# Two routed layers on one core: slot numbers ahead of the z products, base rows transposed behind the next mixing, the last shared down product after the last expert

## The chip, the cores and the metric

One NeuronCore of one Trainium2 chip runs the whole kernel in one launch. The metric is the device time of the launch in microseconds (us); lower is better. Engines are named as in the profile: PE is TensorE (PEld its weight loads), DVE is VectorE, ACT is ScalarE, POOL is GpSimd, SP is SyncE, which here only issues DMAs.

## The reference, cut to what matters

```python
# L0: x is 64 x 32 x 256 (2048 tokens of width 256)
h0 = einsum('bct,bcd->bdt', x, w[subjects]) + b[subjects]        # a 32x32 mixing for each of 64 items
h = relu(h0 @ W1 + b1)
alpha = softmax(h @ W2 + b2)                                      # 8 mixture weights a token
x = x + sum_k alpha_k * (U_k @ (V_k @ h0))                        # K=8, R=64
# L1: c is the conditioned token, 256x256 weights of one of 16 kinds for each item
c = einsum('bsi,bio->bso', x, W[id]) + b[id]
scores = softmax(c @ gate_w.T); topk_w, topk_idx = top_k(scores, 6); topk_w = topk_w / topk_w.sum()
# each expert takes at most 384 tokens, in token order
# 64 experts of hidden width 176: silu(c @ wg.T) * (c @ wu.T) @ wd.T, weighted, added back to the token
y = routed + (silu(c @ sh_gate.T) * (c @ sh_up.T)) @ sh_down.T    # shared expert of width 352
x = x + y
```

## The kernel before, in words

The order on each engine is written out by hand, one function an engine, and semaphores join them. There are four stages.

*Token groups.* Four groups (g = 0 to 3) of 512 tokens, in four tiles of 128. Features lie on the partitions until the conditioned rows. For each group TensorE mixes (`mix`, L898 to L914: products with `bd` into banks 0 and 1, then layer 1 with W1 into banks 2 and 3, then the first of four VT products, `vx`, into bank 4). `group` (L916) goes on with the mixture logits (L921), `vx(1)` and `vx(2)`, the transposes of the split alpha (L930), `vx(3)`, the spreading of alpha over rows (L938, banks 2 and 3 in turn), and the U products of z (L945). VectorE makes z out of spread alpha and VT product (L723) and adds x to give `x1T` (L727). TensorE transposes x1T into banks 4 and 5 (L954), from which ScalarE fills the rows of `base`, the residual to which all else is added; then come the conditioned rows (`cond`, L966), their transposes, the router logits (L980) and the mixing of the next group.

*Choices and slots.* VectorE takes the eight largest logits of each token (L742), their places (L747), makes a one-hot mask for each of six choices (`OH`, L754), sums them over the choices (`M`, L759) and counts (`mc`, L761). TensorE turns M into ranks within each expert (L1008, bank 6). VectorE reads them (`sa`, `sc`, L784, L785). In the next group, behind x1T, `slots_of_choices` (L694 to L699) multiplies OH by the slot number of each expert, sums over the experts and writes `sli`; the last group does it in its own body. POOL then scatters the token rows (`ctok`, 272 floats) to `slot_rows` in HBM, 24 indirect DMAs a group (L493), after a wait for the last group's rows to land.

*Shared expert.* Three chunks (128, 128 and 96 of 352) of gate and up product (`shared_chunk`, L1024), silu on ScalarE, product on VectorE (`shared_hidden`), then the down product (`shared_down`, L1036), for each of the four groups. The first two chunks of group 0 stand before the last ranks, the rest is done while POOL still scatters.

*Experts.* 64 steps. SP loads the rows of an expert once all scatters have landed (L416), TensorE transposes them (L1059), does gate and up (L1091) and, a step behind, down (L1115, L1116). ScalarE and VectorE scale the rows, and POOL adds them to one of two sums in HBM (L510). At the end the sums are loaded and added to `base` (L882).

## Time and profile before

| | |
|---|---|
| median of 3 runs (lowest to highest) | 564.22 us (561.61 to 564.64) |
| the profiled execution | 566.32 us, span 564.6 us |
| TensorE busy | 497.8 us, 88% |
| VectorE busy | 303.7 us, 54% |
| POOL busy | 298.7 us, 53% |
| ScalarE busy | 187.2 us, 33% |
| mean granted TensorE clock | 0.962 |
| DMA | 117.17 MB, mean 208 GB/s |

The span runs from the first to the last instruction; the time of an execution also holds what lies around it. Busy shares average over stages with different limits, so the stages are read apart. In a timeline row the bracket tells how long the engine had stood still before that row and what it was released by. TensorE's matmuls are pipelined and the ends of their records are modelled: a row's length reaches a little into the next one's start, so distances between starts are the surer measure. A float32 product leaves two records.

### The profile page before, as it was taken

What the parts mean: (1) busy time and instruction counts of PE and PEld (TensorE: products, weight loads), DVE (VectorE), ACT (ScalarE), POOL (GpSimd) and SP (SyncE); (2) the same over time, 40 slices, a digit from 0 to 9 for tenths busy, and PEclk for the clock granted to TensorE, in tenths of its full rate; (3) what the DMA queues carried; (4) which work ended last, traced back from release to release, by engine and by line L of the source; (5) the groups of instructions that cost most, each with busy time, mean ns of one, the idle gap of its engine ahead of it and who ended that gap; (6) DMA issues with size and microseconds to landing.
All of it is one profiled execution on the core that took longest, in us unless ns stands there. A gap on an engine that the chain in (4) does not pass through costs nothing.

```text
span 564.6 us, 10609 instructions
## 1 busy us (share of the span) xinstructions
PE 497.8 (88%) x2505; PEld 362.5 (64%) x2505; DVE 303.7 (54%) x817; ACT 187.2 (33%) x398; POOL 298.7 (53%) x249
## 2 busy tenths in 40 slices
PE   1979898998998999589999999999989999999810
PEld 1525535445453555477888988898889788889710
DVE  6732927657468621254545655555566564555425
ACT  0121122222222010043444545554455454445400
POOL 4001004747747667214776776667646665777540
PEclk9969999999999999899999999999999999999975
DMA  5855937948842692258989999999899989965378
GB/s 172 273 154 183 364 125 218 316 135 281 285 150 109 190 336 109 90 156 226 214 206 237 243 231 243 250 256 219 204 243 254 256 205 242 201 117 91 37 177 303
DMA packets 88184, 117.17 MB, mean 208 GB/s; under 512 B 14464, under 2 KB 74288, under 8 KB 88112
## 3 DMA queue, kind: packets, MB, share of 16 engines
q1 hardware_dynamic: 55456, 57.05, 33.0%
q0 software_dynamic: 21840, 30.18, 25.9%
q10 hardware_dynamic: 10816, 28.97, 16.5%
q8 instruction: 47, 0.77, 0.6%
q14 instruction: 25, 0.20, 0.1%
HBM read 78.88 MB, written 39.16 MB: 209 GB/s over the span
## 4 chain that ended last, share of the span: by engine, by line
PE 69%; DVE 13%; issue 6%; DMA 4%; POOL 4%; ACT 1%; SPq 1%; POOLq 1%; DVEq 0%; ACTq 0%
PE bank L1091 27%; PE bank L1116 9%; PE bank L1115 9%; PE bank L945 5%; PE bank L1059 5%; PE bank L895 4%; POOL slot_rows L493 4%; PE bank L966 3%; DVE M L759 2%; DMA slot_rows<-ctok,sli 1%; DVE OH L754 1%; DMA cw<-acc 1%; DVE sil L652 1%; DMA acc<-OH,sids 1%; PE bank L980 1%
## 5 line engine op out<-in xcount | busy, mean ns | idle before, releaser
L493 POOL DMA_INDIRECT slot_rows<-ctok,sli x96 | 95.9, 999 | 84.7 <-DVE sli L699 51.4
L510 POOL DMA_INDIRECT acc<-sil,sids x64 | 97.6, 1524 | 65.7 <-ACT sil L599 32.8
L510 POOL DMA_INDIRECT acc<-OH,sids x63 | 96.1, 1525 | 54.0 <-issue 33.7
L859 DVE TENSOR_TENSOR hh<-sg,bank 48x384 f32<-48x384 f32 x64 | 35.6, 556 | 58.3 <-ACT sg L586 48.0
L599 ACT ACTIVATE sil<-bank,wcol 128x256 f32<-128x256 f32 x64 | 29.6, 473 | 51.7 <-PE bank L1116 50.0
L599 ACT ACTIVATE OH<-bank,wcol 128x256 f32<-128x256 f32 x64 | 29.8, 473 | 50.9 <-PE bank L1116 48.1
L1059 PE MATMUL bank<-ident,cw 128*128 128x128 f32 x276 | 41.6, 277 | 5.0 <-SPq L315 5.0
L584 ACT ACTIVATE sg<-bank 128x384 f32<-128x384 f32 x64 | 31.4, 490 | 35.1 <-PE bank L1091 34.1
L1059 PEld LDWEIGHTS bank<-ident,cw 128*128 128x128 f32 x276 | 34.6, 143 | 11.9 <-issue 5.7
L1024 PE MATMUL bank<-cTs,sgus 128*128 128x512 f32 (+1 forms) x96 | 42.1, 593 | 0.0
L861 DVE TENSOR_TENSOR hh<-sg,bank 128x384 f32<-128x384 f32 x64 | 35.5, 554 | 2.6
L586 ACT ACTIVATE sg<-bank 48x384 f32<-48x384 f32 x64 | 30.8, 482 | 16.6 <-PE bank L1091 15.7
L895 PE MATMUL bank<-h0T,VTs 128*128 128x512 f32 x64 | 33.7, 663 | 0.0
L945 PE MATMUL bank<-z,UTs 128*128 128x512 f32 x64 | 31.1, 630 | 1.4 <-DVE z L723 1.4
L1024 PEld LDWEIGHTS bank<-cTs,sgus 128*128 128x128 f32 (+1 forms) x96 | 17.2, 181 | 21.6 <-issue 21.4
L854 DVE TENSOR_SCALAR OH<-bank,wcol 128x256 f32<-128x256 f32 x32 | 15.5, 483 | 28.0 <-PE bank L1116 27.5
L854 DVE TENSOR_SCALAR sil<-bank,wcol 128x256 f32<-128x256 f32 x32 | 15.5, 483 | 27.8 <-PE bank L1116 27.4
L1091 PE MATMUL bank<-xgT,wb 128*128 128x160 f32 (+3 forms) x144 | 25.8, 331 | 2.8 <-issue 2.8
L1116 PE MATMUL bank<-wt,hh 128*128 128x256 f32 x92 | 27.4, 379 | 0.0
L1091 PEld LDWEIGHTS bank<-xgT,wb 128*128 128x128 f32 (+1 forms) x144 | 22.9, 194 | 4.3 <-issue 4.1
L723 DVE TENSOR_TENSOR z<-spread,bank 128x512 f32<-128x512 f32 x16 | 10.6, 685 | 27.4 <-ACT spread L550 27.4
L576 ACT ACTIVATE sil<-bank 128x512 f32<-128x512 f32 (+1 forms) x12 | 7.1, 595 | 49.0 <-PE bank L1024 49.0
(225 smaller groups left out, 945.7 us busy)
## 6 DMA issues: line engine op xcount, KB each, us to landing
cw<-in_cW SPq DMA_DIRECT2D x64, 256.0 KB, 4.0
cw<-slot_rows SPq DMA_DIRECT2D x94, 136.0 KB
wb<-in_wblk ACTq DMA_DIRECT2D x10, 496.0 KB
slot_rows<-blank SPq DMA_DIRECT2D x72, 68.0 KB
acc<-zrow POOLq DMA_DIRECT2D x2, 2048.0 KB
cw<-acc SPq DMA_DIRECT2D x8, 512.0 KB, 6.1
bd<-in_wblk ACTq DMA_DIRECT2D x8, 496.0 KB
z<-in_wblk ACTq DMA_DIRECT2D x8, 496.0 KB, 4.2
```

Source lines behind the costliest of these rows:

```text
L493: pool.indirect_dma_start(slots_d, bass.IndirectOffsetOnAxis(sli[:, g % 2, k, t:t + 1], 0), ctok[:, g % 2, t, :], None, bounds_check=SLOTS ...
L510: pool.indirect_dma_start(acc[u % 2], bass.IndirectOffsetOnAxis(sids[0:rows, u % SR, j:j + 1], 0), yo[u % UE][0:rows, j, :], None, bounds_ ...
L599: act.activation(yo[u % UE][:, j, :], bank[5 + j][:, 0:D], ACT.Copy, scale=wcol[:, u % SR, j:j + 1]).then_inc(s_ys, 1)
L859: v.tensor_tensor(hh[0:FT, u % 2, 1, :], sg[0:FT, 1, :], bank[4][CU:CU + FT, 0:CAP], ALU.mult).then_inc(s_hh, 1)
L861: v.tensor_tensor(hh[:, u % 2, 0, :], sg[:, 0, :], bank[3][:, 0:CAP], ALU.mult).then_inc(s_hh, 1)
L895: last = mm(bank[4 + o][:, :], VTs[:, c, o * P:(o + 1) * P], h0T[:, c, :], start=c == 0, stop=c == DC - 1)
L945: last = mm(bank[o][:, :], UTs[:, c, o * P:(o + 1) * P], z[:, c, :], start=c == 0, stop=c == KC - 1)
L1024: last = mm(bank[GUB[s_] + a][0:n, :], sgus[:, c, a, lo:lo + n], cTs[:, g, c, :], start=c == 0, stop=c == DC - 1)
L1059: return tr(bank[c][:, j * P:(j + 1) * P], xg[:, u % UE, j, c * P:(c + 1) * P], ident[:, :])
L1091: ins = mm(bank[o][0:m, 0:n], w(b, c), xgT[u % UE][:, c, 0:n], start=c == 0, stop=c == DC - 1)
L1115: mm(o, hh[:, u % 2, 0, j * P:(j + 1) * P], down_first(u % NW), start=True, stop=False)
L1116: return mm(o, hh[:, u % 2, 1, j * P:(j + 1) * P], wt[u % NW], start=False, stop=True)
```

## The change

The transposes of x1T and ScalarE's copies to `base` move behind the next group's mixing and ahead of layer 1; for the last group, behind the first two shared chunks. `cond` takes tiles 0 and 1 together and waits for each half of x1T by itself. `slots_of_choices` is cut in two: `slots_begun` stands in front of the z products of the next group, `slots_summed` between the second and the third. The one-hot masks are held in bf16 (`OHb`, in the memory of `xgT2`) and M is made by three additions in place of a reduction. VectorE's copy of the next group's mixed rows (`mixed`) moves ahead of the search for places. The last VT product is done in two halves, the second after two spreads. In the last group the ranks and slots come ahead of the second and third shared product and of the choice weights. POOL waits for a group's pair (slots and weights) and no longer for the landing of the group before; each group has its own semaphore. The shared down product of the last group goes to the end: one tile ahead of the last expert's down product, three behind it.

```diff
+        ones_and_sums = xgT2[:, :, :, :].rearrange("p a k n -> p (a k n)").bitcast(BF16)
+        OHb = ones_and_sums[:, 0:TOPK * TG * E].rearrange("p (k n) -> p k n", n=TG * E)
+        OHt = ones_and_sums[:, TOPK * TG * E:(TOPK + 3) * TG * E].rearrange("p (k n) -> p k n", n=TG * E)
...
-        GUB = [4, 0, 2]
+        GUB = [0, 2, 4]
+        SDB = [(7, 6), (0, 1)]
...
-            for q in range(2):
-                sp.wait_ge(s_scat[q], 16 * TOPK * TG * G // 2)
+            for g in range(G):
+                sp.wait_ge(s_scat[g], 16 * TOPK * TG)
...
-                if g:
-                    pool.wait_ge(s_scat[(g - 1) % 2], ((g - 1) // 2 + 1) * 16 * TOPK * TG)
-                pool.wait_ge(s_pair, g + 1)
+                pool.wait_ge(s_pair, 2 * (g + 1))
...
+            def base_rows(g):
+                for h in range(2):
+                    act.wait_ge(s_x1p, 2 * g + h + 1)
+                    act.activation(base[:, g * TG + 2 * h:g * TG + 2 * h + 2, :],
+                                   bank[4 + h][:, :].rearrange("p (t d) -> p t d", d=D), ACT.Copy).then_inc(s_base, 1)
+
...
+                if g < G - 1:
+                    mixed(g + 1)
                 act.wait_ge(s_m8, g + 1)
                 act.activation(Lm[:, :, :], Lm[:, :, :], ACT.Exp).then_inc(s_m8e, 1)
                 act.activation(v8m[:, :, :], v8m[:, :, :], ACT.Exp).then_inc(s_m8e, 1)
                 if g < G - 1:
+                    base_rows(g)
                     hidden(g + 1)
 
+            mixed(0)
...
+            def slots_begun():
                 link(v.tensor_tensor(sc[:, :], sc[:, :], sa[:, :], ALU.add))
-                link(v.tensor_tensor(OH[:, :, :], OH[:, :, :], sc[:, :].unsqueeze(1).to_broadcast([P, TOPK, TG * E]), ALU.mult))
...
+            def slots_summed(g):
                 link(v.reduce_sum(slf[:, :, :], OH[:, :, :].rearrange("p k (t e) -> p k t e", e=E), AX.X))
                 v.tensor_copy(sli[:, g % 2, :, :], slf[:, :, :]).then_inc(s_pair, 1)
+
...
+                if g:
+                    slots_begun()
                 for c in range(KC):
+                    if g and c == 2:
+                        slots_summed(g - 1)
...
-                    link(v.reduce_sum(M[:, :], OH[:, :, :].rearrange("p k n -> p n k"), AX.X))
+                    link(v.tensor_tensor(OHt[:, :, :], OHb[:, 0:3, :], OHb[:, 3:6, :], ALU.add))
+                    link(v.tensor_tensor(M[:, :], OHt[:, 0, :], OHt[:, 1, :], ALU.add))
+                    link(v.tensor_tensor(M[:, :], M[:, :], OHt[:, 2, :], ALU.add))
...
-                    shared_hidden(0, 1)
-
-                dve.wait_ge(s_m8e, 2 * g + 2)
...
+                else:
+                    choice_weights(g)
...
-                    slots_of_choices(g)
+                    slots_begun()
+                    slots_summed(g)
+                    shared_hidden(0, 1)
+                    shared_hidden(0, 2)
+                    choice_weights(g)
...
+            def base_rows(g):
+                for h in range(2):
+                    for c in range(DC):
+                        for t in (2 * h, 2 * h + 1):
+                            last = tr(bank[4 + h][:, (t % 2) * D + c * P:(t % 2) * D + (c + 1) * P], x1T[:, c, t * P:(t + 1) * P], ident[:, :])
+                    last.then_inc(s_x1p, 1)
...
-                for c in range(3):
-                    spread_alpha(c)
+                spread_alpha(0)
+                spread_alpha(1)
+                vx_part(KC - 1, 1).then_inc(s_vx, 1)
+                spread_alpha(2)
...
+                def cond(tiles):
+                    for t in tiles:
+                        pe.wait_ge(s_cw[t], 16 * BT * (g + 1))
+                        mm(bank[COND[t]][:, 0:D], ohb[:, g * BG + t * BT:g * BG + (t + 1) * BT, :].rearrange("p b s -> p (b s)"), cb3[:, :],
...
-                pe.wait_ge(s_base, 2 * g + 2)
...
                     mix(g + 1)
+                    base_rows(g)
+                    layer1(g + 1)
                 else:
                     shared_chunk(0, 0)
                     shared_chunk(0, 1)
+                    base_rows(g)
...
             pe.wait_ge(s_flags, 2)
+            pe.wait_ge(s_hs, len(SCH) * (G - 1) + 1)
             pe.sem_inc(s_tick, 1)
             tokens(0, 0)
             tokens(1, 1)
-            pe.wait_ge(s_sb, 2 * G)
+            pe.wait_ge(s_hs, len(SCH) * G)
+            pe.wait_ge(s_sb, 2 * (G - 1))
             all_steps(step)
+            shared_down(G - 1, [0])
             down(E - 1, E - 1)
+            shared_down(G - 1, range(1, TG))
 
```

TensorE, group 1 (the last two thirds of a group): from the transposes of alpha to the conditioned rows. Before, then with the change (L968 is L930, L919 L895, L976 L938, L985 L945, L1002 L966).

```order
L930 MATMUL bank<-identb,als 24x128 x4
L895 MATMUL bank<-h0T,VTs 128x512 x2
L938 MATMUL bank<-alT,sel 128x512 x3
L945 MATMUL bank<-z,UTs 128x512 x2
L938 MATMUL bank<-alT,sel 128x512
L945 MATMUL bank<-z,UTs 128x512 x6
L954 MATMUL bank<-ident,x1T 128x128 x8
L961 MATMUL bank<-cb,ohb 128x256
L966 MATMUL bank<-cw,x1T 32x256 x8
L961 MATMUL bank<-cb,ohb 128x256
L966 MATMUL bank<-cw,x1T 32x256 x8
```

```order
L968 MATMUL bank<-identb,als 24x128 x4
L919 MATMUL bank<-h0T,VTs 128x512
L976 MATMUL bank<-alT,sel 128x512 x2
L919 MATMUL bank<-h0T,VTs 128x512
L976 MATMUL bank<-alT,sel 128x512
L985 MATMUL bank<-z,UTs 128x512 x2
L976 MATMUL bank<-alT,sel 128x512
L985 MATMUL bank<-z,UTs 128x512 x6
L995 MATMUL bank<-cb,ohb 128x256 x2
L1002 MATMUL bank<-cw,x1T 32x256 x16
L995 MATMUL bank<-cb,ohb 128x256
```

The second half of the last VT product stands behind two spreads, and the eight transposes L954 are gone from between the U products and the conditioned rows.

TensorE, where they now are: from the router logits (L1017) over the next mixing (L931) to layer 1 (L948).

```order
L1017 MATMUL bank<-gTs,cTs 128x64 x8
L928 MATMUL bank<-bias,onesb 128x512
L931 MATMUL bank<-bd,x_g 128x128 x4
L928 MATMUL bank<-bias,onesb 128x512
L931 MATMUL bank<-bd,x_g 128x128 x4
L939 MATMUL bank<-ident,x1T 128x128 x8
L948 MATMUL bank<-h0T,W1s 128x512 x4
L919 MATMUL bank<-h0T,VTs 128x512 x2
```

The transposes (L939) stand between the mixing and layer 1.

VectorE, group 1, from the last split of alpha to the first copy to ctok. Before, then with the change (L753 is L723, L757 is L727; OHb is written as xgT, in whose memory it lies).

```order
L719 CAST als<-alr 128x32 [waits vector_chain]
L723 TENSOR_TENSOR z<-spread,bank 128x512 [waits spread_ready,vx_in_psum] x4
L727 TENSOR_TENSOR x1T<-xT_g,bank 128x512 [waits u_in_psum,xT_loaded]
L727 TENSOR_TENSOR x1T<-xT_g,bank 128x512 [waits u_in_psum]
L696 TENSOR_TENSOR sc<-sc,sa 128x256
L697 TENSOR_TENSOR OH<-OH,sc 128x1536 [waits vector_chain]
L698 TENSOR_REDUCE slf<-OH 128x24 [waits vector_chain]
L699 CAST sli<-slf 128x24 [waits vector_chain]
L734 COPY ctok<-bank 128x256 [waits cond_rows_in_psum] x2
```

```order
L745 CAST als<-alr 128x32 [waits vector_chain]
L708 TENSOR_TENSOR sc<-sc,sa 128x256
L709 TENSOR_TENSOR OH<-xgT,sc 128x1536 [waits vector_chain]
L753 TENSOR_TENSOR z<-spread,bank 128x512 [waits spread_ready,vx_in_psum,vector_chain]
L753 TENSOR_TENSOR z<-spread,bank 128x512 [waits spread_ready,vx_in_psum]
L712 TENSOR_REDUCE slf<-OH 128x24
L713 CAST sli<-slf 128x24 [waits vector_chain]
L753 TENSOR_TENSOR z<-spread,bank 128x512 [waits spread_ready,vx_in_psum] x2
L757 TENSOR_TENSOR x1T<-xT_g,bank 128x512 [waits u_in_psum,xT_loaded]
L757 TENSOR_TENSOR x1T<-xT_g,bank 128x512 [waits u_in_psum]
L762 COPY ctok<-bank 128x256 [waits cond_rows_in_psum] x2
```

The product and the sum that give the slots stand before and among the z products, not behind x1T; the wait for landed rows of two groups ago is where it was.

TensorE, end of the shared expert and first row transposes: before, then with the change (L1064 is L1024, L1077 L1036, L1101 L1059).

```order
L1036 MATMUL bank<-sds,hs 128x256 x12
L1024 MATMUL bank<-cTs,sgus 128x512 x4
L1024 MATMUL bank<-cTs,sgus 96x512 x4
L1036 MATMUL bank<-sds,hs 128x256 x12
L326 TENSOR_LOAD facts
L1067 COMPARE_AND_BRANCH
L1059 MATMUL bank<-ident,cw 128x128 x2
```

```order
L1077 MATMUL bank<-sds,hs 128x256 x12
L1064 MATMUL bank<-cTs,sgus 128x512 x4
L1064 MATMUL bank<-cTs,sgus 96x512 x4
L331 TENSOR_LOAD facts
L1109 COMPARE_AND_BRANCH
L1101 MATMUL bank<-ident,cw 128x128 x2
```

The last twelve products L1036 are gone from here; three of them stand ahead of the last expert's down product and nine behind it, at the end of the program.

## Rows read from the trace of the kernel before

**Rows 1.** Page, part 4: the chain of waits, shares of the span by engine
```profile
PE 69%; DVE 13%; issue 6%; DMA 4%; POOL 4%; ACT 1%; SPq 1%; POOLq 1%; DVEq 0%; ACTq 0%
```

**Rows 2.** Windows: length, busy us of five engines, granted clock, DMA share, GB/s
```profile
235.00:240.00 5.00, 2.13 (x9) 1.59 (x9) 0.94 (x4) 0.83 (x2) 0.00 (x0) 0.52 0.41 111
...
350.00:400.00 50.00, 49.53 (x262) 43.52 (x261) 28.35 (x77) 24.64 (x56) 33.56 (x23) 1.00 0.96 231
```

**Rows 3.** Timeline, TensorE, group 1 to 2: start, us, work, [idle before]
```profile
112.62 0.38 PE L938 MATMUL bank<-alT,sel 24*128 24x512 bf16 x1 [0.47 <-ACT spread L550]
113.41 1.98 PE L945 MATMUL bank<-z,UTs 128*128 128x512 f32 x4 [0.41 <-DVE z L723]
...
134.17 3.70 PE L912 MATMUL bank<-h0T,W1s 128*128 128x512 f32 x8 [1.31 <-DVE h0T L621]
...
139.94 0.20 PE L1008 MATMUL bank<-M,tri 128*128 128x64 bf16 x1 [0.35 <-DVE mc L761]
```

**Rows 4.** Timeline, VectorE, same stretch
```profile
112.67 1.28 DVE L723 TENSOR_TENSOR z<-spread,bank 128x512 f32<-128x512 f32 x2 [3.71 <-ACT spread L550]
...
122.15 1.76 DVE L697 TENSOR_TENSOR OH<-OH,sc 128x1536 f32<-128x1536 f32 x1
123.95 1.75 DVE L698 TENSOR_REDUCE slf<-OH 128x24 f32<-128x1536 f32 x1
...
134.03 2.09 DVE L754 TENSOR_TENSOR OH<-iota,i8f 128x256 f32<-128x256 f32 x6
136.16 2.82 DVE L759 TENSOR_REDUCE M<-OH 128x256 bf16<-128x1536 f32 x1
```

**Rows 5.** Timeline, TensorE, last group, shared expert and start of the expert stage
```profile
157.32 1.45 PE L954 MATMUL bank<-ident,x1T 128*128 128x128 f32 x8
...
175.59 0.20 PE L1008 MATMUL bank<-M,tri 128*128 128x64 bf16 x1 [1.76 <-DVE mc L761]
...
218.97 7.03 PE L1024 MATMUL bank<-cTs,sgus 128*128 128x512 f32 x16
227.41 5.46 PE L1036 MATMUL bank<-sds,hs 128*128 128x256 f32 x24 [1.40 <-DVE hs L686]
236.53 1.09 PE L1059 MATMUL bank<-ident,cw 128*128 128x128 f32 x4 [3.67 <-SPq L315]
...
239.84 2.98 PE L1091 MATMUL bank<-xgT,wb 128*128 128x160 f32 x12
...
244.72 1.90 PE L1091 MATMUL bank<-xgT,wb 128*128 128x160 f32 x12 [1.47 <-issue]
```

**Rows 6.** Timeline, VectorE, last group and first expert
```profile
176.64 0.41 DVE L771 TENSOR_REDUCE zs<-Lm 128x4 f32<-128x256 f32 x1
...
180.78 0.41 DVE L784 TENSOR_SCALAR sa<-bank 128x256 f32<-128x256 f32 x1
...
182.02 1.76 DVE L697 TENSOR_TENSOR OH<-OH,sc 128x1536 f32<-128x1536 f32 x1
...
185.60 0.32 DVE L699 CAST sli<-slf 128x24 int32<-128x24 f32 x1
...
237.73 0.56 DVE L833 COPY xgT<-bank 128x384 f32<-128x384 f32 x1 [4.13 <-PE bank L1059]
```

**Rows 7.** Timeline, POOL, the scatters of the last two groups
```profile
163.04 0.98 POOL L493 DMA_INDIRECT slot_rows<-ctok,sli  x1 [5.50 <-DVE sli L699]
...
182.57 2.07 POOL L493 DMA_INDIRECT slot_rows<-ctok,sli  x1 [0.30 <-issue]
...
200.48 0.98 POOL L493 DMA_INDIRECT slot_rows<-ctok,sli  x1 [5.56 <-DMA slot_rows<-ctok,sli]
...
230.05 0.98 POOL L493 DMA_INDIRECT slot_rows<-ctok,sli  x1 [0.30 <-issue]
```

**Rows 8.** Timeline, TensorE and VectorE, end of the kernel
```profile
535.93 0.69 PE L1115 MATMUL bank<-hT,hh 128*128 128x256 f32 x2 [1.05 <-DVE OH L854]
...
546.55 1.22 DVE L882 TENSOR_TENSOR base<-base,cw 128x1024 f32<-128x1024 f32 x1 [7.15 <-DMA cw<-acc]
```

123 lines of the change are left out of this document (62 added, 61 removed).

## Prediction

> **What bounds the kernel now.** I read the views in this order. First the chain of waits by engine [rows 1]: TensorE holds 69% of the span, VectorE 13%, POOL 4%. So a change off TensorE pays only where TensorE stands still. The windows [rows 2] then split the span: in the expert stage TensorE is busy 99% of the time at the full clock (2.4 GHz), although the DMA engines show 0.96; in the window just ahead of it the granted clock is 0.52, near the lower level (1.2 GHz). The idle time is therefore in two other places.
>
> The first is the turn from one token group to the next. TensorE's timeline [rows 3] shows four waits in each period: 1.31 us until VectorE's copy h0T ends, 0.35 for the count mc, 0.47 and 0.41 for the first spread weights and z product. That is 2.54 us, in each of three turns.
>
> The second is the way into the expert stage [rows 5]. Before the ranks of the last group TensorE waits 1.76 us; it ends the last shared chunk (L1024) at 226.00 (218.97 + 7.03), does the last down product, and then waits for the first expert's rows: the first gate product starts at 239.84, that is 13.8 us later. Why the rows are late stands in POOL's rows [rows 7]: the third group's scatters start only at 163.04, after its slot numbers (L696 to L699, which VectorE runs behind x1T); before the last 24 scatters POOL waits 5.56 us for the earlier ones to land; its last one starts at 230.05.
>
> **The change part by part.** All is summed against the profiled execution, 566.3 us with a span of 564.6; the median of the runs shown (564.2) lies 2.1 lower, and my forecast is given for the median.
>
> *Transposes of x1T moved behind the next mixing.* The eight transposes (L954) hold TensorE from 157.32 to 158.60, 1.28 us [rows 5]. They leave the path to the router and go to where TensorE waits 1.31 for h0T. The router and the mixing come 1.28 earlier and layer 1 starts as long after the mixing as now. Gain 1.28 in each turn. The new wait of VT's first product for ScalarE's two base copies costs nothing, since layer 1 (eight records, 3.70 us, [rows 3]) covers them.
>
> *Mask count.* The reduction that makes M takes 2.82 us [rows 4]; in its place stand additions over 768, 256 and 256 columns in bf16. No row shows these. The slow bound is the float rate of the product L697, 1.76 us for 1536 columns [rows 4]: 0.9 + 0.4 + 0.4 = 1.7. The fast bound is half of it, 0.9. I take 1.7, the nearest row of the same operation. h0T's copy now stands ahead of the index search; the mixing ends at 132.86 (134.17 less 1.31, [rows 3]), so the copy can't start before that, and the compares start 0.7 later than now, the count ends 0.4 earlier: about 139.5, where TensorE comes at 139.59 (139.94 less 0.35). So the 0.35 goes, by a margin of 0.1 at the slow bound. Bounds of this term: 0 to 0.35 a turn.
>
> *The last VT product split around the first two spreads.* ScalarE and z then work under its second half: 0.88 of waits goes. In the first group I count nothing for it.
>
> *Slot numbers in front of the z products.* This puts work on VectorE where TensorE waits for it. L696 and L697 (0.4 + 1.76) go into the hole that ends with z, 3.71 us long [rows 4] and now 0.9 shorter: 2.8 for 2.2, margin 0.6. L698 and L699 (1.75 + 0.2) go behind z1. Two U products of 1.8 or so and a spread [rows 3] stand between z0 and the need for z2, which leaves 3.3 us after z1 for 2.0 of slots and 0.7 of z2. I cost it at nothing; if the cover is gone, z is late by what exceeds it. The three turns give 3 x (1.28 + 0.35 + 0.88) = 7.5.
>
> *The last group up to the shared expert.* The router comes 1.28 earlier again; the transposes now fill most of the 1.76 wait. The ranks start 1.8 earlier (175.59 to 173.8). The third chunk must now wait for ScalarE's base copies, about 0.45, so it and all later chunks are 1.35 earlier: the last one ends at 224.65, on a time axis from which the 7.5 is not yet taken.
>
> *The dispatch.* VectorE's work: the ranks are read from 174.15, sa to sli takes 5.1 (180.78 to 185.92, [rows 6]), so 179.3; two products hs bring 180.6; the weights take 1.8 (eight instructions from 176.64, [rows 6]), so the pair is complete at 182.4. POOL: the third group's slots are done 5.0 before x1T's end, at 152.3, plus 0.9 to the first scatter = 153.2; 24 scatters at 1.28 (0.98 and 0.30, [rows 7]) end at 184.0. One scatter took 2.07 instead of 0.98 while L697 ran [rows 6, 7]; I add that 1.1: 185.1. So the last 24, with no landing wait between, are bound by POOL itself and the last starts at 214.7. It was 230.05, from which the first row transposes took 6.5 (236.53, [rows 5]): 221.2 now, the second 223.6 (2.43 behind). TensorE comes there at 224.65, so its own work decides, with 3 us to spare. That is the turn of the bound: the dispatch was last, now TensorE is.
>
> *The last down product at the end.* Out of this place go 5.4 us (24 records, 5.46 [rows 5]). From 224.65: silu and hs take 1.41 (226.00 to 227.41), VectorE's copy of the first rows 0.56 [rows 6], the second's transposes 0.6 at the full clock; the first gate product starts at 227.2, not 239.84: 12.6 earlier. It took 2.98 at the low clock where the next, as wide, took 1.90 [rows 5]: 1.1 more. At the end one tile (1.3) fills a wait of 1.05 before the last expert's down product [rows 8]; the 0.25 over is hidden by POOL, which still scatters the rows of the expert before. The other three tiles (4.0) end near 543 on the old axis, and the first sum is taken at 546.55 [rows 8]. Cost 0.
>
> *Sum.* 7.5 + 12.6 + 1.1 = 21.2 us. The profiled time would be 545.1; the median **543.0 us**.
>
> *A rule weighed.* During L697, which reads two operands of SBUF, one scatter took 1.1 us longer, and the fifteen ahead of it lost 0.3 in all (163.04 to 182.57 for 15 x 1.28 = 19.2, [rows 7]). The sum takes 1.1. The Trainium skill (SBUF — State Buffer, "SBUF: two separate sides") says that a VectorE operation with two SBUF inputs and a GpSimd operation that reads SBUF exclude each other for the whole instruction. By that rule the compares and the new additions would hold POOL too; the first rival works this out from rows.
>
> **The rivals.**
> - *The dispatch still ends last.* If each two-operand product on VectorE during the third group's scatters holds POOL in full: L697 1.76, six compares 2.1 [rows 4], the additions 1.7, and small ones by my estimate 1.3 = 6.9 instead of 1.1. The rows are 5.8 later, 227.0 and 229.4; the gate product starts near 230.2, 3 us later: 546. For it: the 2.07 in rows 7 and the narrow margin. Against it: the fifteen scatters before ran beside the compares and lost only 0.3. The same place would show a late landing of scatters that queue without a wait, beside eight experts' weights. Chance 0.12, 545.5 to 549.
> - *A new wait for z.* If VectorE is late at z, a turn keeps its 0.88 and pays up to what the slot block takes, 4.1 us [rows 4]. Three turns lose 3 x 2 to 3 x 4: 549 to 555. Against it: the 0.6 margin, and nothing in the block is new but the bf16 operand. Chance 0.07.
> - *The expert stage is the DMA engines'.* At 0.96 they may be what ends it, so an earlier start gives nothing there and only prefetched weights hide it: no change within 0.5%. Against it: TensorE at 99%. Chance 0.02.
> - *Slower: TensorE's clock in the expert stage.* The place is L1091: a product row took 2.98 at the lower level, 1.90 later, so each microsecond at that level loses about 0.36. To turn 21 us of gain into a loss over 2.8, some 67 us of the stage would have to run at 1.2 GHz. It was granted 1.00 there [rows 2], and the change makes TensorE idle less; the clock stretches differ between programs. 565 or more. Chance 0.03.
> - *More gain than summed,* 536 to 538.5, if the earlier idle parts of the groups also lose their low clock. Chance 0.04.
>
> **How the numbers follow.** The forecast has 0.72, with a range of its own of 539 to 545.5: no count wait removed (+1.05), the base wait or first steps 1 us longer, code or clock stalls at the stage's start +-1.5. With the first rival that makes 0.84, so the range is 539 to 549. Of 564.2 us, 0.5% is 2.8 us, about what a measurement can tell from no change. Faster holds the forecast, the first two rivals and the last: 0.95. Same 0.02, slower 0.03.
>
> **What would show it.** Right: TensorE's four waits per turn gone and the period between groups near 33.7 us; z0 not waited for from VectorE; no 5.56 wait of POOL and its last scatter near 207 (214.7 less 7.5); the first gate product near 219.7; the expert stage as long as before; the end, from the last down product on, the same within 0.3. Wrong: a wait for slot_rows ahead of the row transposes of L1101 (the first rival), a wait for z behind the slot products L709 or L712 (the second), a clock under 1.00 in the expert stage (the fourth), or the stage longer by what it starts earlier (the third).

## The result, and the profile after

The changed kernel takes 539.66 us in the median of 10 runs (535.57 to 541.27), the kernel before 565.21 us beside it (10 runs, 561.61 to 569.58). The ratio is 0.953, with a 95% interval of 0.949 to 0.957. On the 564.22 us shown at the start that makes 537.8 us: faster, as forecast, and 1.2 us under the lower end of the range. The profiled execution took 540.83 us with a span of 539.1, against 566.3 and 564.6: 25.5 us less, where 21.2 were summed.

First the chain of waits by engine in the changed kernel, which answers to [rows 1]:

```profile
PE 86%; DVE 6%; issue 3%; DMA 2%; ACT 1%; POOLq 0%; SPq 0%; POOL 0%; DVEq 0%; ACTq 0%
```

VectorE and POOL held 17% of the chain and hold 6% now. TensorE's timeline in group 1 shows why; it answers to [rows 3]:

```profile
88.26 1.05 PE L931 MATMUL bank<-bd,x_g 128*128 128x128 f32 x8
...
90.10 3.70 PE L948 MATMUL bank<-h0T,W1s 128*128 128x512 f32 x8
93.64 1.88 PE L919 MATMUL bank<-h0T,VTs 128*128 128x512 f32 x4
95.47 0.20 PE L1046 MATMUL bank<-M,tri 128*128 128x64 bf16 x1
...
97.50 3.68 PE L919 MATMUL bank<-h0T,VTs 128*128 128x512 f32 x8
...
104.08 0.39 PE L976 MATMUL bank<-alT,sel 24*128 24x512 bf16 x1
104.39 1.98 PE L985 MATMUL bank<-z,UTs 128*128 128x512 f32 x4
...
106.63 5.42 PE L985 MATMUL bank<-z,UTs 128*128 128x512 f32 x12
```

None of the rows has a bracket: the waits for the count, the spread, z and h0T are gone. The second part of the U products (six products, twelve records, behind the fourth spread) starts at 41.05, 73.84, 106.63 and 139.55, so the periods are 32.79, 32.79 and 32.92; before they were 37.96, 36.27 and 36.27. A period of this kind is called a turn below. VectorE in the same stretch, which answers to [rows 4]:

```profile
89.35 0.69 DVE L634 COPY h0T<-bank 128x512 f32<-128x512 f32 x1 [0.59 <-PE bank L931]
...
93.30 0.56 DVE L787 TENSOR_TENSOR xgT<-xgT 128x768 bf16<-128x768 bf16 x1
93.89 0.29 DVE L788 TENSOR_TENSOR M<-xgT 128x256 bf16<-128x256 bf16 x1
...
94.54 0.87 DVE L791 TENSOR_TENSOR mc<-mc,M 128x64 bf16<-128x64 bf16 x4
...
100.96 1.76 DVE L709 TENSOR_TENSOR OH<-xgT,sc 128x1536 f32<-128x1536 bf16 x1
103.64 1.28 DVE L753 TENSOR_TENSOR z<-spread,bank 128x512 f32<-128x512 f32 x2 [0.92 <-ACT spread L561]
104.84 1.74 DVE L712 TENSOR_REDUCE slf<-OH 128x24 f32<-128x1536 f32 x1
```

The count ends at 95.41 (94.54 + 0.87), and the ranks start at 95.47: there is next to no margin. In the third turn there is none: the count ends at 128.34, the ranks start at 128.39, 5.51 behind layer 1 and not 5.37, and that is the 0.13 by which the last period is longer. M takes 1.2 us in three additions (93.30 to 94.54), where the reduction took 2.82. L709 still takes 1.76, though its masks are bf16 now; its other operand and its result are float. VectorE waits 0.92 for the spread before the first z, so the slot block in front of it costs TensorE nothing.

TensorE in the last group and on the way into the expert stage, which answers to [rows 5]:

```profile
161.39 7.11 PE L1064 MATMUL bank<-cTs,sgus 128*96 128x512 f32 x16 [0.53 <-ACT base L544]
...
204.52 7.03 PE L1064 MATMUL bank<-cTs,sgus 128*128 128x512 f32 x16
211.39 0.60 PE L1101 MATMUL bank<-ident,cw 128*128 128x128 f32 x4
214.09 0.89 PE L1101 MATMUL bank<-ident,cw 128*128 128x128 f32 x4 [2.10 <-DVE xgT L856]
214.92 3.26 PE L1133 MATMUL bank<-xgT,wb 128*128 128x160 f32 x12
...
219.88 1.90 PE L1133 MATMUL bank<-xgT,wb 128*128 128x160 f32 x12 [1.26 <-issue]
```

From the start of the last sixteen shared products (204.52, L1064) to the first gate product it is 10.40 us, where it was 20.87. No row waits for SP or a DMA any more; the first row transposes follow the chunk at once. The wait that is left is one for VectorE, which makes the last shared product before it copies the first expert's rows. And the first gate product is no shorter than before, 3.26 us. POOL's scatters, which answer to [rows 7]:

```profile
140.52 0.98 POOL L496 DMA_INDIRECT slot_rows<-ctok,sli  x1 [1.31 <-DVE sli L713]
...
157.32 1.03 POOL L496 DMA_INDIRECT slot_rows<-ctok,sli  x1 [0.30 <-issue]
...
162.52 2.24 POOL L496 DMA_INDIRECT slot_rows<-ctok,sli  x1 [0.31 <-issue]
...
202.41 0.98 POOL L496 DMA_INDIRECT slot_rows<-ctok,sli  x1 [0.30 <-issue]
```

The third group's scatters start at 140.52, the last group's follow without a gap, and the last one starts 9.0 us before the first row transposes (211.39). Before, these transposes came 6.5 us behind the last scatter [rows 5, 7]; so some 2.5 us are to spare. Last the end of the kernel, TensorE and VectorE, which answers to [rows 8]:

```profile
510.08 1.46 PE L1077 MATMUL bank<-sds,hs 128*128 128x256 f32 x6
511.38 0.61 PE L1157 MATMUL bank<-hT,hh 128*128 128x256 f32 x2
...
513.99 4.06 PE L1077 MATMUL bank<-sds,hs 128*128 128x256 f32 x18
...
518.08 0.69 DVE L705 TENSOR_TENSOR base<-base,bank 128x512 f32<-128x512 f32 x1 [1.91 <-PE bank L1077]
522.57 1.23 DVE L908 TENSOR_TENSOR base<-base,cw 128x1024 f32<-128x1024 f32 x1 [3.80 <-DMA cw<-acc]
```

The shared down product fills the wait before the last expert's, and its last result is added 3.8 us before the first sum comes: the end is hidden.

Laid end to end, the profiled difference is: first group 0.4 (41.41 to 41.05), the three turns 12.0, from there to the first gate product 12.6 (87.93 to 75.37), gate product to POOL's last scatter -0.3 (303.15 to 303.45), the end 1.0 (15.99 to 15.02 from that scatter to the last addition). That is 25.6 unrounded, against 25.5 of span.

### The profile page after: what moved, and what is told of

It is laid out like the page before. It is cut to its first block, busy times and chain, and to the rows that moved or that the text cites. A ratio compares the mean times of both kernels' runs of the same rounds, so it can differ in the third digit from the quotient of the medians.

```text
span 539.1 us, 10609 instructions
## 1 busy us (share of the span) xinstructions
PE 492.4 (91%) x2505; PEld 362.2 (67%) x2505; DVE 297.3 (55%) x825; ACT 187.2 (35%) x398; POOL 300.3 (56%) x249
## 4 chain that ended last, share of the span: by engine, by line
PE 86%; DVE 6%; issue 3%; DMA 2%; ACT 1%; POOLq 0%; SPq 0%; POOL 0%; DVEq 0%; ACTq 0%
PE bank L1133 28%; PE bank L1158 10%; PE bank L1157 10%; PE bank L1064 8%; PE bank L985 6%; PE bank L1101 6%; PE bank L919 5%; PE bank L1077 3%; PE bank L1002 3%; PE bank L931 2%; PE bank L1017 1%; DVE sil L665 1%; PE bank L948 1%; DMA cw<-acc 1%; DMA acc<-OH,sids 1%
## 5 line engine op out<-in xcount | busy, mean ns | idle before, releaser
L496 POOL DMA_INDIRECT slot_rows<-ctok,sli x96 | 97.3, 1014 | 56.0 <-issue 28.0
L1101 PE MATMUL bank<-ident,cw 128*128 128x128 f32 x276 | 40.9, 274 | 2.1 <-DVE xgT L856 2.1
L1064 PE MATMUL bank<-cTs,sgus 128*128 128x512 f32 (+1 forms) x96 | 42.2, 593 | 0.5 <-ACT base L544 0.5
L1101 PEld LDWEIGHTS bank<-ident,cw 128*128 128x128 f32 x276 | 34.2, 141 | 9.0 <-issue 2.9
L599 ACT ACTIVATE sg<-bank 48x384 f32<-48x384 f32 x64 | 30.9, 482 | 15.6 <-PE bank L1133 14.1
L919 PE MATMUL bank<-h0T,VTs 128*128 128x512 f32 x64 | 33.1, 642 | 0.0
L1064 PEld LDWEIGHTS bank<-cTs,sgus 128*128 128x128 f32 (+1 forms) x96 | 17.2, 181 | 22.2 <-issue 21.4
L985 PE MATMUL bank<-z,UTs 128*128 128x512 f32 x64 | 31.0, 629 | 0.0
L877 DVE TENSOR_SCALAR OH<-bank,wcol 128x256 f32<-128x256 f32 x32 | 15.4, 482 | 27.2 <-PE bank L1158 25.4
L1077 PE MATMUL bank<-sds,hs 128*128 128x256 f32 (+1 forms) x96 | 21.6, 379 | 0.0
```

The costliest lines, as they stand in the source:

```text
L496: pool.indirect_dma_start(slots_d, bass.IndirectOffsetOnAxis(sli[:, g % 2, k, t:t + 1], 0), ctok[:, g % 2, t, :], None, bounds_check=SLOTS ...
L919: return mm(bank[4 + o][:, :], VTs[:, c, o * P:(o + 1) * P], h0T[:, c, :], start=c == 0, stop=c == DC - 1)
L985: last = mm(bank[o][:, :], UTs[:, c, o * P:(o + 1) * P], z[:, c, :], start=c == 0, stop=c == KC - 1)
L1064: last = mm(bank[GUB[s_] + a][0:n, :], sgus[:, c, a, lo:lo + n], cTs[:, g, c, :], start=c == 0, stop=c == DC - 1)
L1077: last = mm(bank[SDB[g == G - 1][t // 2]][:, (t % 2) * D:(t % 2 + 1) * D], hs[0:n, s_, t * P:(t + 1) * P], sds[0:n, s_, :], start=s_ == 0, ...
L1101: return tr(bank[c][:, j * P:(j + 1) * P], xg[:, u % UE, j, c * P:(c + 1) * P], ident[:, :])
```

## The experiments

A whole time from one execution says little here: 16 runs of the changed kernel spread from 535.6 to 542.3 us. Unless a range is given, the whole times below are of one execution. So the variants are read by distances in their traces: the period from one group's twelve U products to the next (32.83 in the changed kernel, mean of three), and the distance from the last group's to the first gate product (75.4). The edits are made in the changed kernel unless said otherwise.

### The parts of the turn, one at a time

**Transposes of x1T back** in front of the conditioned rows, with ScalarE's copies:

```diff
+                base_rows_early(g)
                 def cond(tiles):
...
                     mix(g + 1)
-                    base_rows(g)
                     layer1(g + 1)
```

> The transposes of x1T stand again in front of the conditioned rows, ScalarE's base copies with them; all else as in the change. The period from one group's second U product to the next was 36.27 us before and 32.79 with the change. If the move is worth what the sum said (1.28 a turn), the period is 34.1. If the transposes in their old place also hide a wait for the second half of x1T, which the profile books as their busy time, and the other parts of the turn lose a little more, it is 34.5 to 35. Where a low-clock stretch of 1.7 us near 68 us comes back, the idle time in front of layer 1 is what brings it on.

544.71 us, periods 34.22, 34.43 and 34.22: 1.5 a turn, where 1.28 was summed. The wait for h0T is back with 0.78; the second turn also has a wait of 0.16 for the count. From the U products to the last products of the mixing a turn is 15.85 long, against 14.42 in the changed kernel, and from there to layer 1 it is 1.84 in both: all of the 1.5 lies ahead of the mixing.

**Tiles 0 and 1 of the conditioned rows one by one:**

```diff
-                cond([0, 1])
+                cond([0])
+                cond([1])
```

> The conditioned rows of tiles 0 and 1 are done one after the other, as before; the transposes stay behind the mixing. The sum counted the joint order at nothing: period 32.8. The other theory gives 0.3 to 0.7 a turn more, as tile 0 alone reaches its second half before the second half of x1T is there (0.7 us of VectorE against 0.5 of TensorE): 33.1 to 33.5.

541.19 us, periods 33.34, 33.42 and 33.41: 0.6 a turn, for an edit that the forecast costed at nothing. No timeline row of TensorE shows a wait there. The first tile's sixteen products only have a longer record than the second's (1.38 against 1.07):

```profile
109.14 1.38 PE L1002 MATMUL bank<-cw,x1T 128*32 128x256 f32 x16
...
110.67 1.07 PE L1002 MATMUL bank<-cw,x1T 128*32 128x256 f32 x16
```

What they wait for stands in the weight loads (lines grouped by form: busy, mean ns, idle before them by releaser), here with tiles one by one:

```profile
L1002 PEld LDWEIGHTS bank<-cw,x1T 128*32 128x32 f32 x256 | 6.3, 108 | 8.3 <-DVE x1T L757 4.5 <-issue 0.8
```

and in the changed kernel:

```profile
L1002 PEld LDWEIGHTS bank<-cw,x1T 128*32 128x32 f32 x256 | 7.1, 109 | 5.6 <-issue 0.9 <-DVE x1T L757 0.8
```

x1T is the stationary operand, so the wait for it falls on the loads: 4.5 us in four groups, and 0.8 when the first halves of two tiles come ahead of the second. In group 1 of this run the loads wait 0.58 for the second half. In the kernel before it was not these loads that waited (L966: 5.4 us idle, none of it put down to x1T) but those of the transposes in front of them:

```profile
L954 PEld LDWEIGHTS bank<-ident,x1T 128*128 128x128 f32 x32 | 3.4, 140 | 4.8 <-DVE x1T L727 4.8
```

So the transposes had covered the second half of x1T, and the joint order is needed only once they are gone.

**The last VT product whole:**

```diff
-                vx_part(KC - 1, 0)
+                vx(KC - 1)
...
-                vx_part(KC - 1, 1).then_inc(s_vx, 1)
```

> The last VT product is done in one piece ahead of the three spreads, as before, with the slot numbers still made in front of z. Both theories: the two waits of 0.47 and 0.41 are back, 0.9 a turn, period 33.7, in the first group 0 to 0.3. More than 0.9 would mean that the slot block stands in the way of z once the spreads come later; less would mean the waits had been hidden.

541.8 us, periods 33.65, 33.63 and 33.77: 0.86 a turn, with the waits for spread (0.47) and z (0.41 and 0.43) back. The forecast's 0.88 holds.

**M by one reduction**, of the bf16 masks:

```diff
-                    link(v.tensor_tensor(OHt[:, :, :], OHb[:, 0:3, :], OHb[:, 3:6, :], ALU.add))
-                    link(v.tensor_tensor(M[:, :], OHt[:, 0, :], OHt[:, 1, :], ALU.add))
-                    link(v.tensor_tensor(M[:, :], M[:, :], OHt[:, 2, :], ALU.add))
+                    link(v.reduce_sum(M[:, :], OHb[:, :, :].rearrange("p k n -> p n k"), AX.X))
```

> The mask count is made by one reduction again, of the bf16 masks; it took 2.82 us on float masks, and the three additions take 1.24 in the changed kernel. If reductions of bf16 run as those of float, M is 1.6 later and TensorE waits for it about 0.9 in each turn: period 33.7. If bf16 makes the reduction twice as fast, no wait comes: 32.8. In the last group the rank is later by as much and the start of the expert stage by 0.5 to 1.

545.45 us, periods 34.36, 34.36 and 34.48: 1.57 a turn, where 0.9 was expected, and all of it a wait for the count (1.53, 1.53, 1.64). The reduction takes 2.78 us from bf16 as it took 2.82 from float. So the additions are worth more in the changed kernel than the wait of 0.35 that was read before: the other parts bring TensorE to the ranks earlier against VectorE, and only the cheap M keeps up. The Trainium skill (VectorE: DVE Perf Modes, "The perf-mode tier table") gives tensor_tensor twice the float rate for bf16 in SBUF and tensor_reduce one rate for all. The trace agrees: 256 and 768 columns in bf16 take 0.29 and 0.56 us, 0.53 ns a column; 256 and 1536 in float (L696 and L697 of the kernel before) take 0.41 and 1.76, 1.05 ns a column; and the reduction is unchanged.

**VectorE's copy h0T behind the search for places,** as before:

```diff
-                if not last_group:
-                    mixed(g + 1)
                 for t in range(TG):
                     last = v.max_index(i8[:, t, :], v8[:, t, :], Ls[:, t, :])
...
+                if not last_group:
+                    mixed(g + 1)
```

> VectorE's copy h0T behind the search for places, as in the kernel before, all else as changed. Theory: h0T comes 0.5 later; the transposes now stand in front of layer 1 for 1.0 and hide what the wait of 1.31 before was, but for 0.3; the period is 0.3 longer, 33.1. Rival: the place of the copy is worth nothing, 32.8, or it is worth more since the count comes later as well, 33.4 and above with a wait for the count.

539.6 us, periods 33.18, 33.19 and 33.33: 0.4 a turn, with a wait of 0.44 to 0.59 for h0T and none for the count.

### All of them together, and the clock

The profiled periods of the kernel before hold a second thing. In the first turn L895 x8, behind the mixture logits, takes 5.38 us, and 3.68 in the other two:

```profile
67.73 5.38 PE L895 MATMUL bank<-h0T,VTs 128*128 128x512 f32 x8
...
105.70 3.68 PE L895 MATMUL bank<-h0T,VTs 128*128 128x512 f32 x8
```

The kernel before was profiled again:

> The kernel before, unchanged, in a second profiled execution. In the first one TensorE was granted 0.67 of its clock at 67 to 70 us, behind four short waits of the turn, and that cost 1.7 us; in the changed kernel and in all eight variants it was 1.00 there. Theory: the low clock belongs to the idle time of the turn of the kernel before, so it comes again at 67 to 73 us, and the first period from U product to U product is again near 38.0 where the others are 36.3. Rival: it came by chance of one execution, as the low stretch near 31 to 41 us does, whose length differs between all the variants; then the first period is 36.3 here, and 1.7 of the 25.5 us saved are not the change's.

567.57 us, and all three periods are 37.96 to 37.98. Its second turn, TensorE (timeline):

```profile
94.48 3.70 PE L912 MATMUL bank<-h0T,W1s 128*128 128x512 f32 x8 [1.33 <-DVE h0T L621]
...
100.24 0.20 PE L1008 MATMUL bank<-M,tri 128*128 128x64 bf16 x1 [0.34 <-DVE mc L761]
...
102.27 5.38 PE L895 MATMUL bank<-h0T,VTs 128*128 128x512 f32 x8
```

and the window over it (length, TensorE's busy time, granted clock, DMA share, GB/s):

```profile
102.00:107.00 5.00, 5.00 (x11) 0.66 0.97 318
```

Some 2 to 3 us behind the ranks the granted clock falls to 0.50 (1.2 GHz) for 3 to 4 us, and that costs 1.7 us. It came in one, three and two of three turns in the three executions of the kernel before or of it with one part moved (the last is below): 6 of 9. Behind the ranks of the changed kernel and of its variants with one part undone it is in none. To find which waits bring it, several parts were undone together.

**Four parts undone** (transposes, tiles one by one, VT whole, h0T behind the search; the edits above):

> Four parts of the turn undone together: the transposes of x1T in front of the conditioned rows, tiles 0 and 1 of these one by one, the last VT product whole, VectorE's copy h0T behind the search for places. Theory (the parts add up): 32.8 + 1.5 + 0.6 + 0.86 + 0.3 to 0.5 for h0T = 36.1 to 36.3 from U product to U product at the full clock, with the four waits 1.3, 0.47, 0.41 and 0.16 of the kernel before, and no wait for the count. Rival (they share a cover): under 35.7. On the clock: if the waits for h0T, spread and z are enough, one turn or more is 1.7 longer, with a granted clock of 0.50 some 2 to 3 us behind the ranks; if it takes the count too, none is.

547.29 us, periods 35.72, 35.71 and 35.79, between the theory and its rival. The four cost 2.9 together and 3.3 one by one: they add up but for 0.4. The loads of the conditioned rows wait for no x1T here, though the tiles go one by one; the transposes' loads wait 4.8 for it again, as in the kernel before. The wait for h0T is 1.31, which is 0.5 over that with the transposes alone back. The waits for h0T, spread and z are there, none for the count, and the clock stays at 1.00 behind the ranks:

```profile
100.00:104.00 4.00, 4.00 (x14) 1.00 0.89 273
```

**The same four, and M by one reduction:**

> The same four parts undone and M made by one reduction: the turn of TensorE as in the kernel before, only the slots still stand ahead of z. Theory: the period of the kernel before, 36.27 at the full clock, plus up to 0.4 (the slot numbers stand in the same place on VectorE and take no TensorE time), with the wait for the count at 0.35 or so. On the clock: one or more of three turns at 1.7 more, since all the waits of the kernel before are there again. Rival: the low clock has another cause, and no turn shows it.

553.36 us, periods 36.22, 37.92 and 37.95. The first is that of the kernel before at the full clock (36.27), the other two have the low stretch on top. M costs 0.5 here, not 1.57.

**Transposes back and M by one reduction:**

> Transposes in front of the conditioned rows and M made by one reduction, all else as changed. The waits for h0T (0.8) and for the count (1.5 to 1.9) stand 5 us from each other, those for spread and z are away. The period: 34.2 + 1.6 to 1.8 = 35.8 to 36.0 at the full clock. On the clock: if these two waits bring it, one turn or more shows 0.50 behind the ranks and is 1.7 longer; if not, none.

557.71 us, periods 37.49, 37.67 and 37.49, 35.8 to 36.0 without the low stretch, which is in all three. TensorE's timeline around it, and the window:

```profile
96.47 3.70 PE L952 MATMUL bank<-h0T,W1s 128*128 128x512 f32 x8 [0.78 <-DVE h0T L632]
...
103.61 0.20 PE L1050 MATMUL bank<-M,tri 128*128 128x64 bf16 x1 [1.72 <-DVE mc L787]
```

```profile
105.00:109.00 4.00, 4.00 (x12) 0.57 0.96 333
```

So these executions point to the pair. The wait for h0T alone brought no low turn in three (0.78, and in one of them 0.16 for the count) and three more (1.31 to 1.38), that for the count alone (1.5 to 1.6) in three; the two together, 6 to 7 us apart, brought it in 3 of 3, and with the smaller count wait in 2 of 3 and 6 of 9. Why it comes in some of these turns and not in all stays open.

### The slots and the dispatch

**Slots behind x1T,** as before:

```diff
-                if g:
-                    slots_begun()
                 for c in range(KC):
-                    if g and c == 2:
-                        slots_summed(g - 1)
...
+                if g:
+                    slots_begun()
+                    slots_summed(g - 1)
```

> Slot numbers are made behind x1T again, all of them; the rest as in the change. The turns keep their 32.8 us, since the slot block was hidden either way. The slots of the third group are ready about 9 us later (5 before the end of x1T against 4 behind it), POOL's last scatter starts near 212 in place of 202.4, and the first gate product comes near 220 in place of 214.9, the whole kernel 4 to 6 us longer, if the dispatch had 3 us to spare as worked out. If TensorE had been bound by more than this, it would be under 2 us.

552.48 us, periods 32.78, 33.38 and 38.21, and 82.2 from the last U products to the gate product instead of 75.4. The span is 11.6 longer than the changed kernel's, where 4 to 6 were expected, and a part of it is in a place where none was: the turns. TensorE:

```profile
116.12 0.44 PE L1009 MATMUL bank<-ident,ctok 128*128 128x128 f32 x2 [4.00 <-ACT ctok L566]
...
220.43 1.09 PE L1100 MATMUL bank<-ident,cw 128*128 128x128 f32 x4 [6.29 <-SPq L320]
```

A group's 24 scatters hold POOL for 30.9 us (24 x 1.29), and the turn is now 32.8. With later slots the scatters of group 0 land so late that group 2, which writes the same rows of `ctok`, waits for them, on ScalarE and through it on TensorE. Shorter turns with the slots in their old place run into the dispatch.

**The wait for the landing of the group before** put back on POOL:

```diff
             for g in range(G):
+                if g:
+                    pool.wait_ge(s_scat[g - 1], 16 * TOPK * TG)
                 pool.wait_ge(s_pair, 2 * (g + 1))
```

> POOL waits again for the landing of a group's rows before it starts on the next group. The wait took 5.56 us ahead of the last 24 scatters before, with the weights of eight experts on the queues. With it the last scatter starts near 208 and the first gate product is 2 to 3 us later (5.6 less the 3 to spare). If the wait is short because the weights now load at another moment (2.5 us, as the last landing), it costs nothing.

548.21 us, periods as changed, 80.6 to the gate product: 5.2 more, where 2 to 3 were expected. The expectation counted the wait ahead of the last 24 scatters alone, 4.34 here and 5.56 before [rows 7]; POOL also waits 3.81 and 2.60 ahead of the two groups before. So the last scatter starts 70.7 us behind the last U products and not 62.9. That is 7.8 later, of which the 2.5 to spare cover a part, and TensorE waits for the rows:

```profile
215.37 1.09 PE L1103 MATMUL bank<-ident,cw 128*128 128x128 f32 x4 [5.22 <-SPq L320]
```

**The last shared down product back** in front of the experts:

```diff
-            shared_down(G - 1, [0])
             down(E - 1, E - 1)
-            shared_down(G - 1, range(1, TG))
```

> The last group's shared down product stands ahead of the row transposes again. It takes 5.2 us of TensorE; about 1.4 of the 2.1 us of waiting there is for VectorE's product hs and stays, the rest is covered. The first gate product is 4 to 5 us later (219 to 220) at the full clock or not; at the end nothing is won back, as POOL ends last. Whole kernel 4 to 5 us longer than the change.

549.18 us, 81.8 to the gate product: 6.4 more, where 4 to 5 were expected. The product and the wait for hs ahead of it take 6.9, and the later wait for VectorE's copy is 0.7 shorter (1.43):

```profile
213.04 5.46 PE L1075 MATMUL bank<-sds,hs 128*128 128x256 f32 x24 [1.40 <-DVE hs L699]
```

**The same move made alone, in the kernel before:**

> The kernel before with one part of the change alone: the last group's shared down product goes to the end, one tile ahead of the last expert's down product and three behind it. Going back on this part in the changed kernel cost 6.5 us at the first gate product. Theory (the bound turned): in the kernel before, the first rows come at 236.5 whatever TensorE does, since POOL's last scatter decides, so the gate product stays within 0.7 of 239.84 and the kernel within 1 us of the kernel before. Rival: the down product's time is on the path in both kernels; then the gate product comes about 5 us earlier, near 235.

564.70 us against 566.26 (median of 11 runs), with last U products that start 2.0 us earlier, as the low stretch of the first group is absent (3.7) and one more turn has one (1.7). POOL's last scatter starts at 227.56, and the gate product 9.98 us behind it; in the two executions of the kernel before it was 9.79 and 9.89. TensorE:

```profile
234.12 1.09 PE L1065 MATMUL bank<-ident,cw 128*128 128x128 f32 x4 [10.15 <-DMA cw<-slot_rows]
```

In the first trace of the kernel before TensorE waits 1.40 and 3.67 around the down product, 5.07 in all, and here 10.15 in one piece: the move turned 5.4 us of work into 5.1 us of waiting and gained next to nothing. The same edit is worth 6.4 us where the dispatch is early. That is the turn of the bound, shown from both sides.

### One step further

**The first expert's second copy ahead of the last shared product** on VectorE:

```diff
                 for c in range(len(SCH)):
+                    if g == G - 1 and c == len(SCH) - 1:
+                        dve.wait_ge(s_hz, 1)
+                        dve.wait_ge(s_xp, 2 * UE + 2)
+                        v.tensor_copy(xgT[0][:, 1, :], bank[1][:, 0:CAP]).then_inc(s_xv, 1)
                     shared_hidden(g, c)
```

> VectorE copies the first expert's rows ahead of the last shared product hs, which only the U-shaped gate step needs. The 2.10 us wait of TensorE before the second row transposes becomes 0.9 or so. If the clock fell because TensorE stood still there, the first gate product takes about 1.9 in place of 3.26 and the start of the expert stage gains 1.2 to 2.4 us; if the clock falls all the same, it gains 0.6 to 1.2.

539.93 us. TensorE's wait is 1.34 and not 2.10 (0.9 was expected), the gate product starts 0.8 us earlier against the chunk and takes 1.90. It was run again, beside the changed kernel:

> The variant that copies the second expert's rows behind the second shared product of the last group, and no longer behind the first copy, timed in five rounds. By the one look at it the first gate product starts 0.8 us earlier, of which the clock gave a part. Theory: 0.8 us under the changed kernel, 0.15%, too little for five rounds to tell from no change. Rival: the shorter wait keeps the clock up in each execution, and then it is 2 us under.

> The changed kernel, unchanged, in a second profiled execution and beside the variant that copies the second rows earlier. Theory: the whole is again 26 us under the kernel before, between 535 and 542 us; the twelve U products of the four groups lie again 32.8 apart; only the low stretch near 31 to 41 us and the one at the first gate product differ in length, by up to 4 and 1.6 us, and that is the spread of the times. Rival: the periods differ too.

Again 1.34, and a gate product at the full clock:

```profile
213.59 0.63 PE L1103 MATMUL bank<-ident,cw 128*128 128x128 f32 x4 [1.34 <-DVE xgT L853]
214.46 1.90 PE L1135 MATMUL bank<-xgT,wb 128*128 128x160 f32 x12 [0.25 <-issue]
```

It took 536.88 us in the median of 6 runs (535.31 to 539.58), the changed kernel 540.72 (6 runs, 535.70 to 542.27). Against the kernel before the ratios are 0.948 (0.944 to 0.953) and 0.953 (0.948 to 0.958). The second gate product starts 13.4 and 13.5 us behind the start of the last chunk in its two traces, against 15.4 and 15.3 in those of the changed kernel, so 1.8 us are gained up to there. The intervals of the whole overlap: how much of that is left at the end is not settled. The changed kernel's periods were 32.79, 32.79 and 32.92 again.

## Why the prediction was off, point by point

- **The turns, 7.5 forecast, 12.0 measured: the step that failed.** 1.7 of the 12.0 is the low stretch of the profiled first turn; the rest is 3.4 a turn, where 2.51 was summed. A turn at the full clock can be cut at the mixing and at layer 1. Here are the rows of the kernel before for its third turn (that of layer 1 is the one at 134.17 [rows 3]), and the sum beside the changed kernel's second turn (73.84 to 106.63):

```profile
115.64 5.42 PE L945 MATMUL bank<-z,UTs 128*128 128x512 f32 x12
...
131.81 1.05 PE L904 MATMUL bank<-bd,x_g 128*128 128x128 f32 x8
...
151.91 5.42 PE L945 MATMUL bank<-z,UTs 128*128 128x512 f32 x12
```

| from start to start | before | changed | gain | forecast |
|---|---|---|---|---|
| U products to the mixing's last products | 16.17 | 14.42 | 1.75 | 1.28 |
| from there to layer 1 | 2.36 | 1.84 | 0.52 | 0 |
| layer 1 to the next U products | 17.74 | 16.53 | 1.21 | 0.35 + 0.88 |

  The count and the split VT product are right as a sum; the step that failed is the move of the transposes. "Layer 1 starts as long after the mixing as now" did not hold: the transposes take 0.95 there (89.15 to 90.10), VectorE's copy h0T comes earlier by its new place, which was costed at nothing, and so layer 1 comes 0.52 sooner. And the move and the joint order of tiles 0 and 1 are worth more than the 1.28 of the transposes' records. Undone alone, the one costs 1.5 and the other 0.6; they are not a sum, as the transposes had covered the wait for the second half of x1T. By an estimate from these two, the move with the tiles one by one would have given 0.9 a turn, less than was summed. On TensorE's product rows that wait has no bracket; it stands on the weight loads, which were not read.
- **The low clock in the turn** was a rival, "more gain than summed", at 536 to 538.5 and a chance of 0.04; the measured 537.8 lies in it. The low stretch in the turns went, that of the first group did not, so its mechanism holds in part. It needed the 2.8 us of the turns above as well: either alone would have left the result inside the range. The three traces with the turn of the kernel before lost 1.7, 5.1 and 3.4 us to it, so the profiled execution was the one with the least, and how much of the medians' difference it makes up is not known. The comparison of like rows (5.38 against 3.68 for L895 x8) would have shown it beforehand.
- **M additions.** The fast bound (0.9) was nearer than the slow one that was taken: 1.2 us with the starts. The count wait went, as forecast, with under 0.1 to spare in two turns and 0.1 of it left in the third.
- **The slot block** costs nothing, as forecast: 0.9 of VectorE's idle time is left before z0, where 0.6 was expected. The second rival, a wait for z, did not come.
- **The way to the gate product: 12.6 forecast, 12.6 measured,** by other parts. The start of the last group's last chunk moved 2.1 against the U products, not 1.35: 1.75 of it up to the first shared chunk, where 1.28 was summed (the same step as in the turns); the base wait was 0.53 (0.45). From there it moved 10.5 and not 11.3: 0.7 us pass from the end of VectorE's copy (213.37) to the second transposes, and these take 0.83 from start to start at a clock that falls, not 0.6.
- **The dispatch.** The last scatter starts at 202.4, 5 us before the forecast's 207, of which 4.5 is the shorter turns. The first rival, dispatch still last, did not come. Its mechanism is there, but only with the long product. Three scatters met L709 and took 2.24, 1.90 and 1.43 us instead of 0.98; each ended 0.85 to 0.86 behind L709's end (L709 from 162.15 to 163.91, the scatter from 162.52 to 164.76). A scatter beside six compares of two operands took 1.03. The Trainium skill (SBUF — State Buffer, "SBUF: two separate sides") has a VectorE operation with two SBUF inputs and a GpSimd operation that reads SBUF exclude each other for the whole instruction. The trace agrees in part: the three scatters that began inside L709 were held to its end. But the one ahead of the 1.43 had begun 0.10 before L709 and ran beside it for 0.88, and neither was longer for it:

```profile
100.86 0.98 POOL L496 DMA_INDIRECT slot_rows<-ctok,sli  x1 [0.31 <-issue]
102.15 1.43 POOL L496 DMA_INDIRECT slot_rows<-ctok,sli  x1 [0.30 <-issue]
```

  L709 took its 1.76 (100.96, above), as L697 did in the kernel before at 122.15 [rows 4] with no scatter beside it. By the rival's price the short operations would have held POOL for 5 us more, and they held it for 0.1.
- **The first gate product at full clock, 1.1 forecast, did not come.** It took 3.26 us: TensorE still waits 2.1 us just ahead of it. With that wait at 2.05 to 2.11 the granted clock stayed at 1.00 in three traces (transposes back, M by one reduction, four parts back) and fell in seven; with 1.34 it stayed in both. A short wait alone does not keep it: with the last shared down product back, the waits there are 1.40 and 1.43 with the product between them, and the gate product took 3.51 at 0.50. Nor does the full clock there show at the end: from the start of the last chunk to POOL's last scatter two of the three traces took 313.6 and 313.9 us, the two of the changed kernel 313.9 and 314.7. So what the 1.1 would be worth to the whole is not shown. I took one low window away and did not ask what the new wait would do.
- **The expert stage and the end.** 303.45 us from the gate product to POOL's last scatter against 303.15, and 304.38 against 304.48 in the second pair: the earlier start is kept whole. The end gave 1.0, not 0; in the second pair it was 15.48 against 15.68, so most of it is the landing's own spread.

## What to carry to other kernels

In these traces the wait for a stationary operand stood on the weight loads and not on the products: read the idle time of both before an order of products is costed at nothing. When a change takes a wait away, ask whether two such waits together had cost the clock as well, and compare like rows at different times of the same trace to see it. Where a piece of work is moved out of the way, ask which wait it had covered. A piece of work moved off the path is worth nothing as long as another engine ends last (next to nothing for the down product alone) and was worth 6.4 us once that engine was early: parts of such a change are judged together.

## What the runs showed of the hardware that was not expected

- TensorE's granted clock fell to 0.50 (1.2 GHz) for 3 to 4 us in 11 of 15 turns in which a wait of 0.8 to 1.3 us was followed, 6 to 7 us later, by one of 0.3 to 1.7 us; with one of the two waits alone in none of nine (in one of these the other was 0.16 us).
- The length of a low stretch in one and the same place differs between executions of one kernel: in the first group it ran from 30 to 41 us in one execution of the changed kernel and from 33 to 40 in the other; in the kernel before it ran from 30 to 41 us in one and was absent in the other. The second part of the first group's U products starts at 41.4 and 38.0 us for it, and as early as 37.2 in a variant whose program is the same up to there (the copy h0T put back), against 41.05: up to 4 us.
- Four scatters that began inside a VectorE product of 1.76 us (L697 or L709) ended 0.85 or 0.86 us behind it and took 1.43 to 2.24 us; one that had begun 0.10 us ahead of it took its usual 0.98.
